# Wc in three column groups, norm rows loaded early, parameters spread through DRAM

## The edit

- Wc is laid out in two halves of 768 columns. The first is loaded in two pieces, ahead of the second x and all weights of layer 0; the vector it is multiplied with is padded to 32 columns, and three products of 256 columns go to three groups of 32 columns of TensorE, all in one bank. The rows of gates are made on 2 partitions, spread by one matmul for each sequence, and copied by ScalarE.
- wq, wk and wv have a semaphore each.
- The raw wi, wf, wg and wo move to other places, so the seven norm rows have a place of their own; they are one row in DRAM and come with one broadcasting DMA, issued behind the last group of weights.
- Of the four spreads of the parameters the first stays. For the others TensorE turns the 6 columns of a half to 6 partitions, for both sequences, ScalarE copies them, one DMA writes them to DRAM (`send`), and a broadcasting DMA brings them to all partitions (`fetch`).
- ORDER is another list for all engines.

```diff
--- before.py
+++ after.py
-load_x:0 load_cond0 load_g0 load_qkv load_g1 ada_c scale_bq ada0_z load_cond1 ada0_T load_x:1 ada0_s load_p1 ln1_moments:0
-load_p0 ln1_rstd:0 cond_mm0 ln1_norm:0 ada0_r abs_wa0 abs_wa1 cond_rows0 cond_T0 xn1T:0 cond_f0 ada0_B cond_gate hT:0 sum0
-q_mm:0 mean0 round_wa0 tern_wa0 ada0_q qT:0 ada0_y ada0_mm k_mm:0 ada1_z rows0_copy abs_wa2 v1_mm:0 v0_mm:0 v1:0 kT:0 abs_wa3
-ada1_T ada1_s s_mm:0 ada1_r round_wa1 xb:0 ada1_B cond_mm1 score_max:0 load_mlp nbias:0 ln1_moments:1 load_p2 tern_wa1
...
-load_g2 cond_T1 x2:0 ada1_gate sum1 ln2_moments:0 xn1T:1 hT:1 mean1 ln2_rstd:0 cond_f1 round_wa3 v1_mm:1 round_wa2 ln2_norm:0
-t3 up2:1 round_r8 t4 t5 tern_wi g1:1 round_r6 load_rows ada5_mm0 abs_wm2 up3:1 ada5_y0 g2:1 ln3_moments:0 ln3_moments:1 spread00
-ln3_rstd:3 ada5_mm1 si:1 mx_b:2 th:1 mx_a:3 z_i:2 sq_a:2 forget:0 round_wm2 mx_b:3 sgg:0 am_i:2 ipT_mm:0 z_f:2 fT_mm:1 scan:0
-sq_o:0 z_o:0 ob:1 rows10 a_rstd:2 sq_so:1 spread11 sq_a:3 o_rstd:0 scales_ifg:2 am_o:0 z_f:3 quant_o:0 am_i:3
-round_o:0 so_rstd:1 round_i:2 qTo_mm:0 a_rstd:3 vv:1 rows11 int_o:0 am_f:3 yo:0 round_f:2 qT_i:2 z_g:3 gate_o:0 int_i:2 qT_f:2
...
+load_x:0 load_feat load_cond0 load_cond0b load_x:1 load_qkv ln1_moments:0 load_g0 ada0_z ada_c scale_bq load_cond1 ada0_T
+load_g1 ada0_s load_p0 ada0_r ada0_B ln1_rstd:0 cond_mm0 ln1_norm:0 ln1_moments:1 ln1_rstd:1 cond_rows0 cond_T0 xn1T:0 cond_f0
+gate_steps hT:0 cond_gate:0 k_mm:0 rows0_out:0 xb:0 v1_mm:0 ln1_norm:1 kT:0 q_mm:0 v1:0 ada0_q cond_gate:1 qT:0 abs_wa1 s_mm:0
+rows0_out:1 abs_wa0 v0_mm:0 v0:0 sum0 mean0 cond_mm1 score_max:0 round_wa0 tern_wa0 nbias:0 round_wa1 exp:0 probT_mm:0
...
+v0:1 sum1 s_mm:1 mean1 round_wa2 round_wa3 tern_wa2 ada2_B up0:0 score_max:1 nbias:1 ada2_q exp:1 load_g2 abs_a9 ada2_mm up1:0
+g2:0 abs_a8 ada3_y ada3_mm av_mm:1 g3:0 abs_a2 abs_a10 down0:0 x2:1 abs_a11 ln2_moments:1 load_g3 abs_a5 load_rows ada4_z abs_a4
+t8 ln3_rstd:1 t11 adaT0 rows00 down0:1 mx_a:0 round_r10 mx_b:0 z_i:0 sq_a:0 z_f:0 adaE0 am_i:0 abs_wm1 tern_wf send0 z_g:0 t10
+down1:1 a_rstd:0 mx_a:1 am_f:0 mx_b:1 fetch01 tern_wo z_i:1 am_g:0 scales_ifg:0 z_f:1 am_i:1 sq_a:1 z_g:1 am_f:1 round_i:0
+mx_b:2 fT_mm:0 sg:0 forget:0 qT_f:1 int_i:1 round_wm1 ipT_mm:0 round_g:1 z_f:2 ada5_mm1 fT:0 sq_a:2 z_g:2 round_wm2 sgg:0 scan:0
+yg:1 z_i:3 am_g:2 th:1 send1 vv:0 sg:1 fT_mm:1 forget:1 z_f:3 sq_o:0 scales_ifg:2 ipT_mm:1 fT:1 z_o:0 am_i:3 qT_i:2 round_i:2
+am_f:3 o_rstd:0 fetch10 round_f:2 am_o:0 scan:1 fetch11 sq_a:3 qT_f:2 z_g:3 int_i:2 quant_o:0 ob:1 a_rstd:3 am_g:3 round_o:0
...
         used[1] = KC4 * O6
         wa4 = arena1[:, 0:KC4 * O6].rearrange("p (k n) -> p k n", k=KC4)
-        wc = arena1[:, 8 * O6:12 * O6].rearrange("p (k n) -> p k n", k=4)
+        KT, CT = 2 * D // P, 32
+        wc = [arena1[:, (8 + k) * O6:(9 + k) * O6].rearrange("p (k n) -> p k n", k=2) for k in range(4)]
...
-        COND_BANKS = ((2, 0, 512), (3, 512, 768))
-        cond_rows = sb("cond_rows", [NB, 2, 3 * D])
+        cond_rows = sb("cond_rows", [3 * CT, 2, D])
 
         ADA_BANK, ADA_SUMS, ADA_ROWS, ADA_MAX, ADA_OUT = 7, 0, 128, 300, 400
 
         HALF_CHUNKS = HALF4 // P
         PRODUCT4 = ((ADA_BANK, ADA_OUT), (0, 0))
-        ROW_BANKS = (((4, 5), (6, 7)), ((0, 1), (0, 1)))
+        ROW_BANKS = (4, 5)
+        TURNED_AT = 128
+        ada_turned_rows = [sb(f"ada_turned_rows{h}", [HALF_CHUNKS, NB * P]) for h in range(2)]
         ada_rows = [sb(f"ada_rows{h}", [P, HALF_CHUNKS, NB]) for h in range(2)]
 
...
-                 "wi": rows[:, 0:512], "wf": rows[:, 512:1024], "wg": rows[:, 1024:1536], "wo": rows[:, 1536:2048]}
+                 "wi": staged23[:, 0:512], "wf": staged23[:, 512:1024], "wg": staged23[:, 1024:1536], "wo": arena1[:, STAGED23 + 4608:STAGED23 + 5120]}
         GROUPS = [("wa0", "wa1"), ("wa2", "wa3"), ("wi", "wf", "wg", "wo"), ("wm2", "wm1")]
...
         @block.sync
         def _(sp):
-            sp.dma_start(feat[:, :], t["feat"]).then_inc(s["feat_loaded"], 16)
-            sp.dma_start(bias_rows[:, :], t["bcv"].partition_broadcast(P)).then_inc(s["feat_loaded"], 16)
-
-            def load_cond(h):
-                def part(_):
-                    lo, hi = 3 * D * h, 3 * D * (h + 1)
-                    sp.dma_start(wc[:, :, lo:hi], t["Wc"].rearrange("p (k n) -> p k n", k=4)[:, :, lo:hi])\
-                        .then_inc(cond_sems[h], 16)
+            def load_feat(_):
+                sp.dma_start(feat[:, :], t["feat"]).then_inc(s["feat_loaded"], 16)
+                sp.dma_start(gate_bias[:, :], t["bcv"].partition_broadcast(NB)).then_inc(s["feat_loaded"], 16)
+
+            def load_cond(k, pieces):
+                def part(_):
+                    lo, hi = (8 + pieces[0]) * O6, (8 + pieces[-1] + 1) * O6
+                    sp.dma_start(arena1[:, lo:hi], t["Wc"][:, pieces[0] * O6:(pieces[-1] + 1) * O6]).then_inc(cond_sems[k], 16)
                 return part
 
             def load_weights(k, *names):
                 def part(_):
+                    if k == 2:
+
+                        rounded_by(sp, "wa2")
+                        rounded_by(sp, "wa3")
...
                 return part
 
             def load_qkv(_):
-                for w, n in ((wq, "Wq"), (wk, "Wk"), (wv, "Wv")):
-                    sp.dma_start(w[:, :, 0:D], t[n]).then_inc(s["qkv_loaded"], 16)
+                sp.dma_start(wq[:, :, :], t["Wq"]).then_inc(s["wq_loaded"], 16)
+                sp.dma_start(wk[:, :, :], t["Wk"]).then_inc(s["wk_loaded"], 16)
+                sp.dma_start(wv[:, :, :], t["Wv"]).then_inc(s["wv_loaded"], 16)
...
                 sp.dma_start(w2[:, :, :], t["W2"]).then_inc(s["mlp_loaded"], 16)
 
             def load_rows(_):
-                for n in ("wi", "wf", "wg", "wo"):
-                    rounded_by(sp, n)
-                for n in ("ni", "nf", "ng", "ngn", "no", "nm1", "nm2"):
-                    sp.dma_start(nrow[n], t[n].partition_broadcast(P)).then_inc(s["w_loaded"], 16)
+                sp.dma_start(rows[:, :], t["rows"].partition_broadcast(P)).then_inc(s["w_loaded"], 16)
 
             def load_wa4(k):
                 def part(_):
                     if k in (4, 5):
-                        sp.wait_ge(s["cond_mm"], 2)
+                        sp.wait_ge(s["cond_mm"], k - 3)
                     sp.dma_start(arena1[:, 2 * k * O6:2 * (k + 1) * O6], t["wa4"][:, 2 * k * O6:2 * (k + 1) * O6]).then_inc(wa4_sems[k], 16)
+                return part
+
+            def send_rows(h):
+                def part(_):
+                    sp.wait_ge(s["rows_turned"], h + 1)
+                    sp.dma_start(t["spread"][h].rearrange("b m p -> m b p"),
+                                 ada_turned_rows[h][:, :].rearrange("m (b p) -> m b p", b=NB)).then_inc(s["rows_sent"], 16)
+                return part
+
+            def fetch_rows(h, b):
+                def part(_):
+                    sp.wait_ge(s["rows_sent"], 16 * (h + 1))
+                    sp.dma_start((rows1, rows2)[h][b], t["spread"][h, b].rearrange("(a c) p -> a (c p)", a=3).partition_broadcast(P))\
+                        .then_inc(rows_fetched[h, 1 - h], 16)
...
             def cond_rows_out(h):
                 def part(_):
                     act.wait_ge(s["cond_mm"], h + 1)
-                    for bk_, lo, hi in COND_BANKS:
-                        last = sc.activation(cond_rows[:, h, lo:hi], bank[bk_][0:NB, 0:hi - lo], ACT.Copy)
-                    last.then_inc(s["cond_rows_ready"], 1)
-                return part
+                    sc.activation(cond_rows[:, h, :], bank[2][0:3 * CT, 0:D], ACT.Copy).then_inc(s["cond_rows_ready"], 1)
+                return part
+
+            def rows0_out(b):
+                act.wait_ge(s["cond_T"], b.i + 2)
...
-            def ada5_rows(h, b):
-
-                def part(_):
-                    act.wait_ge(s["spread"], h * NB + b + 1)
-                    out = flat((rows1, rows2)[h][b])
-                    for bk_, lo, hi in zip(ROW_BANKS[h][b], (0, 512), (512, HALF4)):
-                        last = sc.activation(out[:, lo:hi], bank[bk_][:, 0:hi - lo], ACT.Copy)
-                    last.then_inc(s["ada_x"], 1)
+            def first_rows(_):
+                act.wait_ge(s["rows_T"], 1)
+                out = flat(rows1[0])
+                for bk_, lo, hi in zip(ROW_BANKS, (0, 512), (512, HALF4)):
+                    last = sc.activation(out[:, lo:hi], bank[bk_][:, 0:hi - lo], ACT.Copy)
+                last.then_inc(s["ada_x"], 1)
+
+            def turned_rows(h):
+                def part(_):
+                    act.wait_ge(s["rows_T"], h + 2)
+                    sc.activation(ada_turned_rows[h][:, :], bank[PRODUCT4[h][0]][0:HALF_CHUNKS, TURNED_AT:TURNED_AT + NB * P],
+                                  ACT.Copy).then_inc(s["rows_turned"], 1)
...
             def mx_a(b):
-                dve.wait_ge(s["ada_x"], ROWS_MADE + b.i // T)
+                if b.i // T:
+                    dve.wait_ge(rows_fetched[0, 1], 16)
+                else:
```

(121 more changed lines are left out.)

102 lines of the change are left out of this document (54 added, 48 removed).

## The computation

```python
# layer 0: attention and an MLP, modulated by a conditioning vector
cond = concat([t, c]) @ Wc + bc                      # Wc: 512 x 1536
a1, g1, be1, a2, g2, be2 = split(cond, 6)
h = layernorm(x, ln1) * (1 + g1) + be1
x = x + a1 * softmax(q @ k.T / 16) @ v               # q, k, v = h @ Wq + bq, ...
h = layernorm(x, ln2) * (1 + g2) + be2
x = x + a2 * gelu(gelu(h @ W1 + b1) @ W2 + b2)
# layer 1: bitlinear = RMS norm times a norm row, rounded to int8, times a ternary weight
h = bitlinear(silu(c), wa0, na0); h = hgrn_mlp(h, wa1, na1, wa2, na2)
h = rmsnorm(bitlinear(h, wa3, na3, ba3), wr)
s_msa, sc_msa, g_msa, s_mlp, sc_mlp, g_mlp = split(bitlinear(h, wa4, na4, ba4), 6)   # wa4: 1536 x 1536
mx = layernorm(x) * (1 + sc_msa) + s_msa
i, f, g = bitlinear(mx, wi, ni), sigmoid(bitlinear(mx, wf, nf)), bitlinear(mx, wg, ng)
o = rmsnorm(scan(silu(i) * (1 - f), f), gn) * silu(g)
x = x + g_msa * bitlinear(o, wo, no)
m = layernorm(x) * (1 + sc_mlp) + s_mlp
x = x + g_mlp * hgrn_mlp(m, wm1, nm1, wm2, nm2)
# a ternary weight is round(w / mean(abs(w))), cut to -1, 0, 1
```

## The kernel as it stood

| | before |
|---|---|
| median of 2 runs | 193.56 us (192.81 to 194.31) |
| the profiled execution | 192.86 us, span of its slowest core 191.0 us |
| busy: TensorE, VectorE, ScalarE, GpSimd | 135.9, 129.3, 113.2, 95.0 us |
| granted TensorE clock, mean of the slowest core | 0.777 of full speed |
| moved by DMA | 27.09 MB, nearly all of it in the first 81 us |
| chain that ended last | TensorE 26%, VectorE 18%, DMA 14%, ScalarE 13%, GpSimd 12% |

### Profiler output for the unedited kernel

One profiled execution on the slowest core, in us unless ns is written; L12 is line 12 of the kernel. 1 busy time (PEld: TensorE's weight loads), 2 busy tenths in 40 slices (PEclk: granted clock), 3 DMA queues, 4 the chain that ended last, 5 costly groups with the idle time before them and its releaser, 6 DMA issues.

```text
span 191.0 us, 2678 instructions; the slowest of 8 cores (187.4 to 191.0 us)
## 1 busy us (share of the span) xinstructions
PE 135.9 (71%) x779; PEld 91.5 (48%) x779; DVE 129.3 (68%) x370; ACT 113.2 (59%) x209; POOL 95.0 (50%) x152
## 2 busy tenths in 40 slices
PE   0119889997999989586999525796376855668282
PEld 0101468445888878465888503575142322411061
DVE  0300855966856249889961998997899899768731
ACT  0300328536599999689478074964796686346740
POOL 2060000861811014299832990789867697663503
PEclk9999957999699999969688865557657676555757
DMA  3998999999999979900434000000000000000001
GB/s 69 286 322 299 379 303 331 324 316 354 327 337 348 324 268 347 331 3 2 100 51 127 0 0 0 0 3 2 2 0 0 0 0 3 27 29 2 0 0 55
DMA packets 6254, 27.09 MB, mean 142 GB/s; under 512 B 736, under 2 KB 2016, under 8 KB 4704
## 3 DMA queue, kind: packets, MB, share of 16 engines
q1 hardware_dynamic: 6240, 26.92, 43.8%
HBM read 26.40 MB, written 0.52 MB: 141 GB/s over the span
## 4 chain that ended last, share of the span: by engine, by line
PE 26%; DVE 18%; DMA 14%; ACT 13%; POOL 12%; issue 11%; SPq 3%; POOLq 0%; DVEq 0%; ACTq 0%
DMA w<-wa_dram 9%; DMA rows<-nm_dram 6%; PE bank L1408 6%; ACT tern_wm L663 5%; PE bank L1574 4%; PE bank L1415 3%; PE bank L1626 3%; POOL arena L614 2%; DVE tern_wo L1217 2%; PE bank L1483 2%; PE bank L1395 2%; PE bank L1387 2%; ACT arena L814 2%; PE bank L1436 2%; POOL tern_wf L569 1%
## 5 line engine op out<-in xcount | busy, mean ns | idle before, releaser
L1376 PE MATMUL bank<-identh,arena 128*128 128x128 f16 x72 | 10.9, 283 | 17.8 <-ACT arena L814 11.1
L663 ACT ACTIVATE tern_wm<-arena 128x1536 bf16<-128x1536 f32 (+4 forms) x12 | 21.9, 1825 | 0.6
L523 POOL TENSOR_SCALAR ada_ve_b<-ada_ss_b 128x2 f32<-128x2 f32 x6 | 1.2, 193 | 40.8 <-DVE ada_ss_b L1268 40.8
L1483 PE MATMUL bank<-arena,w 128*128 128x256 f32 x64 | 18.1, 442 | 1.0 <-ACT arena L700 1.0
L1376 PEld LDWEIGHTS bank<-identh,arena 128*128 128x128 f16 x72 | 6.0, 120 | 24.9 <-ACT arena L814 16.4
L1626 PE MATMUL bank<-arena,feat 128*2 128x512 f32 (+1 forms) x32 | 12.3, 544 | 5.4 <-DMA arena<-Wc_dram 5.4
L1492 PE MATMUL bank<-arena,w 128*128 128x256 f32 x64 | 15.7, 409 | 0.0
L1483 PEld LDWEIGHTS bank<-arena,w 128*128 128x128 f32 x64 | 13.9, 225 | 3.3 <-ACT arena L700 1.1
L1574 PE MATMUL bank<-tern_wm,arena 128*128 128x512 bf16 x32 | 13.6, 549 | 2.2 <-ACT arena L772 1.2
L1492 PEld LDWEIGHTS bank<-arena,w 128*128 128x128 f32 x64 | 13.0, 206 | 2.0
L598 POOL TENSOR_TENSOR arena<-arena,rows 128x256 f32<-128x256 f32 x12 | 9.9, 841 | 6.1 <-DMA rows<-nm_dram 5.7
(11 more groups left out here) (203 smaller groups left out, 400.5 us busy)
## 6 DMA issues: line engine op xcount, KB each, us to landing
arena<-wa_dram SPq DMA_DIRECT2D x7, 1536.0 KB, 24.1
arena<-Wc_dram SPq DMA_DIRECT2D x2, 1536.0 KB, 19.5
w<-W_dram SPq DMA_DIRECT2D x2, 1024.0 KB, 13.4
arena<-wm_dram SPq DMA_DIRECT2D x1, 2048.0 KB, 10.6
w<-wa_dram SPq DMA_DIRECT2D x1, 1792.0 KB, 16.4
arena<-wm_dram SPq DMA_DIRECT2D x1, 1024.0 KB, 5.2
arena<-wa_dram SPq DMA_DIRECT2D x1, 896.0 KB, 18.3
arena<-x_dram SPq DMA_DIRECT2D x2, 256.0 KB, 16.4
```

The lines of the kernel that those rows point to most:

```text
L663: sc.activation(weight_junk[:, 2 * H * C - size:2 * H * C], x, ACT.Abs, accum_out=absum[:, j:j + 1]).then_inc(s["absum_act"], 1)
L1376: last = te.transpose(unit_bank(b, which).bitcast(f16)[:, a * P:(a + 1) * P], zh[:, (first + a) * P:(first + a + 1) * P, 0], identh[:, :])
L1483: last = te.matmul(bank[3 - q % 2][:, m * S:(m + 1) * S], w1[:, k, (2 * q + m) * P:(2 * q + m + 1) * P], h2T[:, k, :], start=k == 0, stop= ...
```

## Expected

Bound by the weight stream to about 81 us, then a chain of waits, with VectorE fullest from 104 us; 193.6 - 4.2 (rows) - 4.5 (early start) - 0.8 (spreads) = 184 us, 8 times in 10 between 178 and 190 us.

## On the chip

New time over old: 0.906, so faster.

The changed kernel took 175.32 us (median of 12 runs, 174.23 to 179.56). The kernel before took 195.55 us in the runs that were made with it (median of 10), and 193.56 us in the two known ahead. The ratio of the two is 0.906 (95% interval 0.901 to 0.911), so the change makes the kernel 9.4% faster, about 18.2 us of 193.56. About 9.5 us were forecast. Runs in which a die ran slower as a whole are left out of the ratio.

A forecast was written before the change was run, and what follows sets the result against it.

The forecast's parts named there:

- the sum: The whole kernel's forecast: 193.6 - 4.2 - 4.5 - 0.8 = 184 us.
- the fullest engine: From 104 us on: VectorE, busy 17.1 of the 20 us from 120 to 140 us, its work almost unchanged.
- The norm rows: First product with a norm row: loading the rows before the rounding removes GpSimd's wait for them, saving 4.2 us.
- The early start: Product with Wc ends near 12 to 13 us, attention starts 6 to 8 us earlier; 4.5 us reach the end.
- The spreads: Three spreads on TensorE and ScalarE become short turns and transfers; neither engine is the fullest, so 0.8 us saved.
- The danger that was named: Parameters late through DRAM, VectorE waiting in the middle: loss of 4 us, 198 us; slower by over 2%: 0.05.

## Review

### Why the prediction was wrong

The direction was right and the size was not: 184 us were forecast, with 178 us as the lower bound, and the kernel took 175.3 us.

**Main cause.** The gain is larger than forecast because the change also altered the form in which GpSimd rounds weights, from one multiplication to two (the second by 1.0). With this form put back alone, the changed kernel took 183.8 instead of 175.3 us, 8.9 us by the ratios; with the form alone put into the kernel before, that kernel got 5.3 us faster. The step that failed is the sum, which had no term for this: it took the long roundings on GpSimd as unchanged, and said of VectorE that the change leaves its work almost as it was. The six roundings on GpSimd took 18.1 us before and 7.8 us after. They stand on the path, and most of the 8.9 us is made there: from the scales of four weights to the first product with a norm row it took 8.9 us in the changed kernel and 15.1 us with the old form, so 6.2 us. The other part is VectorE, held beside a GpSimd rounding: the stretch ahead of that one was 1.5 us longer with the old form.

VectorE's instructions are nearly the same, but its busy time fell from 129.3 to 120.8 us: in the kernel before, two instructions of 0.28 us took 4.17 and 3.81 us, each up to the end of a GpSimd rounding of 4.84 and 4.16 us that had started first. This fall is not made by the form alone. With only the form changed the busy time was 123.0 us, and in the changed kernel with the old form 122.3 us, so either the form or the rest of the change is enough for most of it. The Trainium skill, "SBUF — State Buffer", section "Who interferes with whom", says that VectorE in a two-port mode and GpSimd share one pair of ports: "Whoever issues first gets the shared pair for the whole instruction". The trace agrees for these two, which ended 0.15 us behind GpSimd's. It does not show in which mode a VectorE instruction runs, and one of the same operation on 128x1536 took its usual 0.56 us in the middle of a GpSimd rounding.

The forecast also called VectorE the fullest engine by 17.1 of 20 us from 120 to 140 us; GpSimd was busy for 17.6 us in that stretch. The engine that the sum left out was as full as the one it watched.

**The number without the form.** With the old form of rounding the changed kernel took 183.8 us, which is what was forecast. That is luck. The three terms measured 5.0, 6.1 and 3.5 us one by one, 14.6 us and not 9.5; and beside the old rounding the early rows are worth next to nothing: rows and early start undone together cost 5.8 us there (183.8 to 189.6 us), the early start alone 6.1 us in the changed kernel, each uncertain by 1 to 2 us.

**The norm rows (4.2 us forecast).** Mechanism right in the changed kernel, size close. With the load held behind the four roundings, in an else unchanged kernel, 5.0 us were lost, and GpSimd waited 4.7 us for the rows.

**The early start (4.5 us forecast of 6 to 8).** The input of attention came 7.6 us earlier (16.6 against 24.2 us), as forecast. With 2 MB of other weights put between the pieces of Wc it came 8.1 us later on the slowest core and the kernel lost 6.1 us, so the size was too small. The argument was that the stream of weights takes as long as before and paces the stage behind. The stream has no fixed length: the load of W1 and W2 is held until two weights are rounded, and a late start holds it longer. With Wc late it was issued at 39.8 to 42.1 us on six cores, whose DMA share from 30 to 50 us was 0.67 to 0.77 and whose spans were 177.1 to 179.2 us, and at 37.1 and 37.4 us on two, with a share of 0.86 and 0.88 and spans of 173.0 and 173.4 us; with Wc early at 30.7 to 34.9 us, with a DMA share of 0.95 and more and spans of 170.4 to 172.5 us. Why the two cores got their load earlier stays open.

**The spreads (0.8 us forecast).** Direction right, size too small by a factor of four, as the reason for it was wrong. With all four spreads on TensorE and ScalarE the kernel took 178.7 us, 3.5 us more, uncertain by some 2 us. The term was counted as if an engine that is not the fullest costs almost nothing. Here two spreads followed each other through the same banks, at 2.9 us each under the lower clock and not 1.8 us, and they and their copies took 7.8 us in the lists of two engines. The danger that was named, late parameters, did not come about: they landed near 121 us and were used first at about 125.5 us.

**What does not add up.** The four pieces cost 23.5 us one by one, more than the 18.2 us gained. The three at the front (old form, late rows, late Wc) cost 20.0 us singly and 14.6 us together, and it is the rows that overlap: late rows lengthen their stretch by 2.6 us alone and by 0.4 us beside the slow rounding (medians of eight cores). So none of the pieces can be called a share of the gain. What the new list of parts is worth by itself was not measured; the last stretch, 45.9 us instead of 49.7 us, has the same length (45.4 to 46.2 us) in all kernels with the new list, and 48.9 us in the kernel before with the new form of rounding.

### What to carry to other kernels

Read every line of a diff that touches an instruction on a long stretch of an engine, also one that computes the same; and before a sum is made, look at each engine for the same instruction and shape at durations far apart (0.28 and 4.17 us), and at what its neighbour does in that time. In a kernel whose engines each walk one fixed list, an engine need not be the fullest to be worth relieving: a part of it can cost its whole duration, at the clock of its own stretch, if the path passes behind it in the list. Ask of a stream of loads which of them wait for an engine: work that starts earlier there can keep the queue from standing idle. Undoing one part at a time measures what it is worth in that kernel; when the parts shorten the same wait, such numbers do not add up, and one run with several undone, cut at the same instructions on all cores, tells where they overlap.

### What the runs showed of the hardware

- A GpSimd multiplication by a scalar per partition, float32 in and int16 out, was slower with one operation than with two. On 128x512 elements it took 1.58 to 2.65 us with one and 0.68 to 1.54 us with two; on 128x1536, 4.16 to 4.93 us against 1.54 to 2.70 us, over all kernels here. The longer ones of 128x512 ran beside VectorE instructions on weights. Why the form matters was not looked into.
- A VectorE instruction on 128x2 elements took 2.90 us beside a GpSimd rounding of 4.93 us, 1.23 us beside one of 2.20 us, and 0.15 us as a rule: being small does not protect an instruction. Another on 128x1536 took its usual 0.56 us inside a GpSimd rounding of 2.62 us.
- One broadcasting DMA of all seven norm rows (1280 KB) landed in 8.8 us with the queue free; in the kernel before, seven transfers of the same bytes took 13.9 us from the first issue to the last landing (89.88 to 103.8 us).
